# A chunk's output with its scaled input summed on TensorE, in the banks of the gated sums, and written by ScalarE

### What is the reference?

```python
def step(h, inp):
    dt_t, B_t, C_t, x_t = inp
    dA = jnp.exp(dt_t[:, :, None] * A)
    h = dA * h + (dt_t * x_t)[:, :, None] * B_t[:, None, :]
    y = jnp.einsum('bds,bs->bd', h, C_t)
    return (h, y)
...
y = ys.transpose(1, 0, 2) + xc * D_param
y = y * jax.nn.silu(z)
return jnp.einsum('bld,od->blo', y, out_proj_w)
...
ym = mamba(chunks, ...)
ym = ym + skip_scale * chunks
```

### What does the change do?

For the first three chunks of each batch (the fourth keeps its path), the scaled input is added on TensorE: a 128x64 matrix `SKIP`, two 64x64 identities one above the other times the skip scale, is made once at the start, and `out_proj` multiplies half of it with the chunk's input into the same PSUM accumulation. The result goes to the banks of the gated sum, 6 and 7, which the gate has just read, and no longer to 2 and 3. ScalarE copies it to SBUF (`chunk_out`) behind the decay and the scaled blocks of state 3, and `skip` is gone from VectorE. The decay of state 3 no longer waits. The start of the next chunk's sum (`direct`) waits for ScalarE's copy instead of the gate, and has moved from state 1 to state 2 in TensorE's order; so has the sum of the new chunk's first product.

```diff
                 def direct(c):
                     if c:
-                        pe.wait_ge(yf_ready, b * NC + c)
+                        pe.wait_ge(ym_done, b * NC + c)
...
                 def out_proj(c):
-                    i = min((c + 1) * NS + 1, NI - 1)
-                    pe.wait_ge(h_ready, b * NI + (i + 1))
+
+                    pe.wait_ge(yf_ready, b * NC + c + 1)
                     p0 = DM * (c % 2)
                     for h in range(NH):
...
+                        at, cols = psum[p0:p0 + DM, 6 + h, :], slice(h * HL, (h + 1) * HL)
+                        mm(at, outp_w[:, :], YF[:, cols], True, False)
+                        m = mm(at, SKIP[p0:p0 + DM, :], xn[p0:p0 + DM, c // 2, cols], False, True)
+                    m.then_inc(op_ready, 1)
...
                 for i in range(1, NI):
                     c = i // NS
-                    if i % NS == 1 and c:
-                        out_proj(c - 1)
                     if i + 2 < NI and is_turned(i + 2):
                         turned_drive(i + 2)
                     if i in TOK_AT:
                         dtx_turn(TOK_AT.index(i))
                     c_row(i)
                     if i % NS == 1 and c:
+                        out_proj(c - 1)
+                        continue
+                    if i % NS == 2 and c:
                         direct(c)
+                        sum_states(i - 2)
                     sum_states(i - 1)
...
-                    if c and s == 3:
-                        act.wait_ge(ym_done, b * NC + c)
                     nc.scalar.activation(DECAY_SB if is_turned(i) else decays[i % 2], DT[:, c, :], ACT.Exp, scale=a_neg[:, s:s + 1]).then_inc(da_ready, 1)
+
+                def chunk_out(c):
+                    act.wait_ge(op_ready, b * NC + c + 1)
+                    p0 = DM * (c % 2)
+                    nc.scalar.activation(halves(YM[p0:p0 + DM, c // 2, :]), ysum[p0:p0 + DM, :, :], ACT.Copy).then_inc(ym_done, 1)
...
                     scale_blocks(i)
+                    if i >= NS and i % NS == 3:
+                        chunk_out(i // NS - 1)
...
-                def skip(c):
-                    dve.wait_ge(op_ready, b * NC + c + 1)
-                    p0 = DM * (c % 2)
-                    v.scalar_tensor_tensor(halves(YM[p0:p0 + DM, c // 2, :]), halves(xn[p0:p0 + DM, c // 2, :]),
-                                           scal[p0:p0 + DM, 0:1], op[p0:p0 + DM, :, :], ALU.mult,
-                                           ALU.add).then_inc(ym_done, 1)
-
                 for i in range(NI):
...
-                    if c and s == 2:
-                        skip(c - 1)
...
+            fold(v.tensor_tensor(SKIP, ident[:, 0:DM], ident[:, DM:P], ALU.add))
+            fold(v.tensor_scalar(SKIP, SKIP, scal[:, 0:1], None, ALU.mult))
```

More of the change, by code:

```diff
@@ L293, in build_front @@
         B_TOK = ffn_w.rearrange("p c o -> p (c o)").rearrange("p (n c k) -> p n c k", n=NB, c=NC)
+        SKIP = FB[:, 0:DM]
         def square_tile(c):
@@ L298, in build_front @@
         decays = [psum[:, 2 * k:2 * k + 2, :].rearrange("p h n -> p (h n)") for k in range(2)]
-        op = psum[:, 2:4, :]
         crep = psum[:, 4:6, :]
@@ L841, in out_proj, with last_out_proj @@
                 def out_proj(c):
-                    i = min((c + 1) * NS + 1, NI - 1)
-                    pe.wait_ge(h_ready, b * NI + (i + 1))
+                    pe.wait_ge(yf_ready, b * NC + c + 1)
                     p0 = DM * (c % 2)
                     for h in range(NH):
-                        if c == NC - 1 and h == 0:
+                        at, cols = psum[p0:p0 + DM, 6 + h, :], slice(h * HL, (h + 1) * HL)
+                        mm(at, outp_w[:, :], YF[:, cols], True, False)
+                        m = mm(at, SKIP[p0:p0 + DM, :], xn[p0:p0 + DM, c // 2, cols], False, True)
+                    m.then_inc(op_ready, 1)
+                def last_out_proj():
+                    c, p0 = NC - 1, DM * ((NC - 1) % 2)
+                    pe.wait_ge(h_ready, b * NI + NI)
+                    for h in range(NH):
+                        if h == 0:
                             pe.wait_ge(yf_half, b + 1)
@@ L849, in out_proj @@
                             pe.wait_ge(yf_ready, b * NC + c + 1)
[L850 to L853, removed]
+                        mm(psum[p0:p0 + DM, 2 + h, :], outp_w[:, :], YF[:, h * HL:(h + 1) * HL], True,
+                           True).then_inc(op_ready if h else op_half, 1)
                 pe.wait_ge(bc_spread, b * (3 * NC * 16) + 3 * NC * 16)
@@ L872, in scans @@
                 xhat_turn(b + 1, 0)
-                out_proj(NC - 1)
+                last_out_proj()
                 xhat_turn(b + 1, 1)
@@ L1718 @@
 PREP_EPS, PREP_DVE, PREP_ALL = 6, 11, 11 + 3 + 2 + 6 + 5 + 1
-FOLD_NBR, FOLD_WG, FOLD_DVE = 12, 14, 20
+FOLD_NBR, FOLD_WG, FOLD_DVE = 12, 14, 22
 FIRST_AT = 18
```

### What did one profiled run look like?

How to read it: one execution, slowest core, us unless ns; L and a number is a source line. 1 busy time by engine, 2 the same in 40 slices (tenths; PEclk the granted TensorE clock), 3 DMA queues, 4 the chain that set the end, 5 groups by cost and what they waited for, 6 DMA issues and landing times. The chain is left out here.

```text
span 1807.9 us, 23191 instructions
## 1 busy us (share of the span) xinstructions
PE 1595.5 (88%) x6677; PEld 1034.0 (57%) x6678; DVE 1155.4 (64%) x1354; ACT 996.8 (55%) x1946; POOL 1078.0 (60%) x574
## 2 busy tenths in 40 slices
PE   5588888989888888988898988878999999999997
PEld 2244335644444553443564444456688888888896
DVE  2699998489997579999749999846422222222222
ACT  5868765877873877876587787331122222222222
POOL 0599991379995149999037999400355555555543
PEclk9799999999999999999999999987799999999999
DMA  3356650156662055665016676552022222222221
GB/s 105 113 187 220 230 200 1 53 192 219 244 199 94 1 169 195 226 222 187 2 55 204 213 244 211 201 245 72 25 38 38 36 40 35 35 38 38 38 31 26
DMA packets 78402, 222.45 MB, mean 123 GB/s; under 512 B 12588, under 2 KB 31349, under 8 KB 74966
## 3 DMA queue, kind: packets, MB, share of 16 engines
q1 hardware_dynamic: 62390, 202.54, 32.5%
q0 software_dynamic: 15904, 18.66, 6.5%
HBM read 199.76 MB, written 19.82 MB: 121 GB/s over the span
## 5 line engine op out<-in xcount | busy, mean ns | idle before, releaser
L475 PE MATMUL psum<-HC_sb,ident_sb 128*128 128x512 f32 x768 | 369.7, 608 | 36.7 <-POOL HC_sb L1282 26.1
L2024 ACT ACTIVATE hgt_sb<-psum_moe,b_sb 128x256 f32<-128x256 f32 (+1 forms) x312 | 116.3, 455 | 424.7 <-PE psum_moe L1924 424.7
L475 PE MATMUL psum<-experts_sb 64*128 64x512 f32 (+5 forms) x834 | 257.5, 552 | 59.6 <-DVE HC_sb L1602 17.0
L2176 DVE TENSOR_TENSOR YS_sb<-psum_moe,b_sb 128x256 f32<-128x256 f32 x71 | 30.1, 424 | 356.8 <-PE psum_moe L1924 356.8
L1924 PE MATMUL psum_moe<-XGT_sb,w1s_sb 128*128 128x256 f32 (+1 forms) x1248 | 254.6, 362 | 1.3 <-DVE XGT_sb L2161 0.9
L1924 PE MATMUL psum_moe<-experts_sb,hgt_sb 128*128 x1136 | 251.7, 379 | 0.7 <-DVE YS_sb L2176 0.7
L1162 ACT ACTIVATE psum<-experts_sb 128x1024 f32<-128x1024 f32 x168 | 186.0, 1108 | 117.3 <-DVE experts_sb L1592 70.1
L475 PEld LDWEIGHTS psum<-HC_sb,ident_sb 128*128 128x128 f32 x768 | 140.5, 192 | 191.2 <-issue 105.4
L1899 POOL DMA_INDIRECT out<-YS_sb,scat_sb x71 | 128.9, 1815 | 202.2 <-DVE YS_sb L2180 188.1
L1184 ACT ACTIVATE experts_sb<-experts_sb 128x128 f32<-128x128 f32 x704 | 227.7, 388 | 20.0 <-PE psum L478 16.9
L1924 PEld LDWEIGHTS psum_moe<-XGT_sb,w1s_sb 128*128 128x128 f32 x1248 | 219.1, 192 | 27.2 <-DVE w1s_sb L2167 1.2
(11 more groups left out here) (305 smaller groups left out, 2428.1 us busy)
## 6 DMA issues: line engine op xcount, KB each, us to landing
X_XT_sb<-bc_rows SPq DMA_DIRECT2D x116, 512.0 KB, 4.0
DA_sb<-bc_rows SPq DMA_DIRECT2D x88, 512.0 KB, 5.1
experts_sb<-bc_rows SPq DMA_DIRECT2D x40, 512.0 KB, 5.2
SQ_sb<-bc_rows SPq DMA_DIRECT2D x40, 512.0 KB, 5.9
T_sb<-bc_rows SPq DMA_DIRECT2D x20, 512.0 KB, 5.3
experts_sb<-w1T SPq DMA_DIRECT2D x8, 1024.0 KB, 19.9
experts_sb<-w2T SPq DMA_DIRECT2D x8, 1024.0 KB, 21.9
X_sb<-x_tok SPq DMA_DIRECT2D x5, 1024.0 KB, 6.9
```

Source lines behind the costliest of these rows:

```text
L475: return nc.tensor.matmul(o, lhsT, rhs, start=start, stop=stop, **k)
L2024: m = nc.scalar.activation(HGT[:, k, 4 * h + q, 0:w], psum[:, 2 * h + q // 2, (q % 2) * 2 * P:(q % 2) * 2 * P + w], ACT.Gelu, bias=b1[:, b ...
```

### What were the times without the change?

| | before |
|---|---|
| median of three runs | 1814.84 us |
| the profiled execution: time, span | 1809.67 us, 1807.9 us |
| PE busy | 1595.5 us (88%) |
| DVE busy | 1155.4 us (64%) |
| ACT busy | 996.8 us (55%) |
| POOL busy | 1078.0 us (60%) |
| scan on DVE (L1592), 128x1024 | 2271 to 2277 ns |
| product on POOL (L1282), 128x1024 | 2367 ns |
| `skip` on DVE (L1635), 64x1024, 12 in all | 1248 ns median |

### What did the forecast say?

GpSimd was taken to set the pace in the four scan stages. One batch of 2.72 and three of 2.24 us gave 9.4 us; 1814.84 - 9.4 is about 1805.5 us, range 1802 to 1811.

### Did it help?

The edit cost 0.93% of the run time.

The changed kernel takes 1830.72 us (median of four runs, 1826.53 to 1832.75) against 1813.71 us for the kernel before on the same chip: a ratio of 1.0093, with a 95% interval of 1.0073 to 1.0112. It is slower by 17 us. The profiled execution spans 1824.7 us (before 1807.9).

What follows compares the result with a forecast made beforehand.

Steps and rivals of the forecast that it cites:

- GpSimd sets the pace in the scan stages, and time taken off VectorE counts only where GpSimd waits for it.: At the third chunk boundary GpSimd is busy 25.00 of 25 us; VectorE savings count only where GpSimd waits behind the skip.
- the 2.24 us that the forecast had counted as gain: At boundary two, GpSimd's waits of 1.40 and 0.84 us gone, in each of three batches; 2.72 us in the first.
- The skip goes from VectorE, and with it ScalarE's wait.: VectorE loses the 1.29 us skip and ScalarE's decay of state 3 its wait for it, 6.30 us at one boundary.
- the 2.65 us forecast there: At boundary two, scan 3 begins 1.29 + 1.36 = 2.65 us sooner.
- TensorE and ScalarE both have room for the two matmuls and the copy.: Per chunk, two added matmuls on TensorE and a copy of about 1.1 us on ScalarE fit.
- Decay 4 should still be ready before scan 3 ends.: On ScalarE, despite the added copy of about 1.1 us, decay 4 is ready before VectorE's scan 3 ends.
- Boundaries one and three bring nothing.: There GpSimd runs on without a gap behind the skip, so no time comes back.
- At boundary two the waits of 1.40 and 0.84 us vanish.: GpSimd's waits for scan 3's state (1.40 us) and the small reciprocal (0.84 us) go; 1.52 and 1.20 in batch one.
- The strongest way to slower: Copy some 3 us late at twelve boundaries, product buffers full, GpSimd loses about 0.7 us each beyond the gain: 1823 us; 0.05.

### Why was the prediction wrong?

It forecast 1805.5 us, a gain of 9 us; the kernel took 1830.72 us, a loss of 17. **The main cause:** at each of the twelve chunk boundaries the sum of the next chunk's first product on TensorE comes late, so that a product buffer isn't given back in time and GpSimd, which sets the pace, stands still: 2.03, 2.01 and 1.31 us at the three boundaries of the third batch. With a fourth product buffer, and all the work and its order kept, these waits went (the second on to another one) and the four scan stages fell from 598.65 to 586.29 us, against 583.99 before the change. The sum is late mainly by the two matmuls added to the projection ahead of it: without them the stages took 580.81 us.

- *GpSimd sets the pace in the scan stages, and time taken off VectorE counts only where GpSimd waits for it.* Right, and more widely than it was used: VectorE now waits 38.0 us ahead of its scans of turned states (1.9 before), for the turned drive of state 6 and the decay of state 4, and all of these waits were still there in the kernel with the fourth buffer, in which 12.36 of the 14.66 us came back. But there GpSimd did wait for VectorE at boundary two, for the small reciprocal: 2.85 us in the third batch, more than the 2.24 us that the forecast had counted as gain.
- *The skip goes from VectorE, and with it ScalarE's wait.* Right. At the first boundary of the third batch scan 3 begins 4.4 us behind the start of the gate instead of 5.9, at the second 4.5 instead of 7.4, so that the 2.65 us forecast there came as 2.9.
- *TensorE and ScalarE both have room for the two matmuls and the copy.* This is the step that failed. The prediction gave no reason for the room. In the kernel before, in 25 us around the third boundary, TensorE had been busy for 22.71 us and ScalarE for 16.70, and a busy share is in any case no measure of a path in which each piece waits for the last: gate, projection, copy, diagonal term (the matmuls that start the next chunk's sum), first sum, GpSimd's buffer. Before the change the first sum ended 6.0 us behind the gate's end, with about 1 us to spare; after, 8.9 us. The two matmuls alone made the projection 4.07 us long (1.93 us without them); leaving them out gave back 17.84 us in the scan stages, and the whole kernel then took 1814.56 us, the time of before. The Trainium skill, "TensorE: Matmul & The Clock Gate", section "Why this matters for your kernels", says that a single matmul over 32 rows takes as long as one over 128; the trace agrees for 64 rows, since the four added records of 64 rows took about as long as the four of 128 (4.07 - 1.93 = 2.14 us, and 1.93 us).
- *Decay 4 should still be ready before scan 3 ends.* Wrong by 1.23 us at the first boundary of the third batch, and by 12.0 us over twelve, because ScalarE waits 3.22 us for the projection with the copy ahead of the decay in its order. By the first point this did not make the loss.
- *Boundaries one and three bring nothing.* Wrong: they brought 2.03 and 1.31 us of new waiting.
- *At boundary two the waits of 1.40 and 0.84 us vanish.* Wrong: they became 2.01 and 0.76 us. Even without the scaled matmuls 1.05 and 0.78 us were left there, as the copy stood behind ScalarE's own work for state 3 and began 1.2 us behind the projection's end.
- *The strongest way to slower* named the right mechanism: the next chunk's sums wait for the copy, product buffers stay full, GpSimd loses, 1823 us. It asked for a copy that comes some 3 us late and didn't hold that against the trace, in which the first sum had a spare of 1 us and the added matmuls alone take 2. At the first boundary of the third batch the sum came 2.9 us later, and the kernel was another 8 us slower than that price. Its chance of 0.05 was the second error.

The new order on TensorE followed from the banks: the result now lies in the banks of the sum, so the next chunk's sum can't start until ScalarE has read it, and in the meantime three products wait. The Trainium skill, "TensorE: Matmul & The Clock Gate", section "Step-by-step: what each phase is for", says that matmuls keep their program order; the trace agrees, in that the turned drive of state 6 began at 744.95 us, as the sum ahead of it came to its end, though the blocks that ScalarE scales for it had been ready since 743.13, and that moving it ahead of that sum in another run took VectorE's wait for it from 26.0 to 5.4 us and handed 18 us of waiting to the products behind (the time stayed at 1832.0 us).

Left open: with the fourth buffer the whole kernel still took 10 us more than before, though its scan stages took only 2.3 us more. TensorE's mean granted clock was lower there (0.959 to 0.962; 0.966 or more in twelve of thirteen runs of before). The stretch between the first two batches, in part at a mean clock of 0.86 instead of 0.95, took 5.3 us more (149.87 against 144.55), but it was long in the changed kernel too (148.33). One of the thirteen runs of before had a clock of 0.960 as well, and it took 1820.11 us against their median of 1814.51. What lowered the clock wasn't tried. Open too is how the detour's share splits between ScalarE's copy and the turned drive of state 4, which now stands ahead of the new chunk's sum on TensorE.

### What carries over to other kernels?

Before work is moved off a full engine, follow the path that hands its buffers back, and write down its spare time: here it was about 1 us, and two matmuls on the path took 2. A busy share says nothing of that path. Idle time on an engine that isn't the pacemaker is not a loss of the same size: five sixths of the loss came back here while VectorE's 38.0 us of idle time stayed, though a part of it held GpSimd up elsewhere. Putting a result into banks that the next accumulation needs makes that accumulation wait for whoever reads the result out; what other banks would have given wasn't run.

### What did the runs show that was not expected?

An inferred releaser named the wrong engine in all four batches: GpSimd's wait at the first boundary (2.0 to 2.2 us) stood against VectorE's scan, which happened to end within about 0.2 us of TensorE's sum, and the waits written in the kernel, with a run that had another buffer, showed which of the two it was. And a kernel whose scan stages got 12 us shorter gave back only 6 us as a whole, at a lower mean granted clock.
